# Eighteen loads cut from one input tensor of 128 rows instead of from twelve tensors

**Trace summary.** How to read it: one execution, slowest core, us unless ns; L and a number is a source line. 1 busy time by engine, 2 the same in 40 slices (tenths; PEclk the granted TensorE clock), 3 DMA queues, 4 the chain that set the end, 5 groups by cost and what they waited for, 6 DMA issues and landing times.

```text
span 106.6 us, 2214 instructions; the slowest of 8 cores (103.6 to 106.6 us)
## 1 busy us (share of the span) xinstructions
PE 97.9 (92%) x654; PEld 88.8 (83%) x654; DVE 78.2 (73%) x353; ACT 72.1 (68%) x197; POOL 62.6 (59%) x91
## 2 busy tenths in 40 slices
PE   6779699999999899999999894999999999999980
PEld 6667588788889899999898882988999999999940
DVE  0413799999999999996945999754875338769990
ACT  6054249842749848796999999859999969960000
POOL 4037139565949995580309952934999451879620
PEclk9999999999999999999999999679999999999999
DMA  2987999830000000000000000000000000000225
GB/s 54 229 241 235 336 286 228 286 129 8 0 0 6 0 6 3 0 0 0 0 6 0 0 0 0 0 0 3 0 9 0 0 0 0 6 0 0 78 111 205
DMA packets 3435, 6.57 MB, mean 62 GB/s; under 512 B 480, under 2 KB 1504, under 8 KB 3424
## 3 DMA queue, kind: packets, MB, share of 16 engines
q1 hardware_dynamic: 3424, 6.44, 19.9%
HBM read 5.39 MB, written 1.05 MB: 60 GB/s over the span
## 4 chain that ended last, share of the span: by engine, by line
PE 67%; DMA 8%; DVE 6%; ACT 5%; POOL 5%; issue 3%; SPq 2%; ACTq 1%; DVEq 0%; POOLq 0%
PE psum L834 61%; DMA raw<-in_wqk_dram 8%; PE psum L830 5%; POOL rstd L400 2%; DVE hT_lo L592 1%; POOL squares L389 1%; POOL xb L410 1%; DVE XA L623 1%; ACT H L427 1%; DVE XB L809 1%; ACTq L83 1%; POOL squares L391 1%; ACT tT L517 1%; ACT ea L506 1%; DVE vy L778 1%
## 5 line engine op out<-in xcount | busy, mean ns | idle before, releaser
L306 POOL TENSOR_TENSOR rstd<-var,minus_half 128x2 f32<-128x2 f32 x12 | 8.4, 699 | 15.2 <-DVE var L703 7.7
L592 DVE TENSOR_TENSOR hT_lo<-psum,hT_hi 128x512 fp32r<-128x512 f32 x16 | 10.9, 686 | 5.8 <-ACT hT_hi L440 3.5
L440 ACT ACTIVATE hT_hi<-psum 128x512 fp32r<-128x512 f32 x12 | 7.0, 603 | 3.9 <-PE psum L830 3.9
L834 PE MATMUL psum<-pw_lo,hidden_hi 128*128 128x258 f32 x32 | 9.5, 297 | 0.0
L834 PE MATMUL psum<-hT_lo,pw_hi 128*128 128x256 f32 x32 | 9.2, 288 | 0.2 <-DVE hT_lo L592 0.2
L834 PE MATMUL psum<-vy,eb 128*128 128x257 f32 x32 | 9.2, 414 | 0.0
L834 PE MATMUL psum<-pw_hi,hidden_lo 128*128 128x258 f32 x32 | 9.0, 283 | 0.0
L834 PE MATMUL psum<-pw_hi,hidden_hi 128*128 128x258 f32 x32 | 9.0, 282 | 0.0
L427 ACT ACTIVATE H<-XB,nmr,rstd 128x256 f32<-128x256 f32 x16 | 8.8, 602 | 0.4 <-DVE nmr L585 0.4
L834 PE MATMUL psum<-hT_hi,pw_hi 128*128 128x256 f32 x32 | 8.9, 278 | 0.0
L834 PE MATMUL psum<-hT_hi,pw_lo 128*128 128x256 f32 x32 | 8.9, 278 | 0.0
(11 more groups left out here) (172 smaller groups left out, 362.4 us busy)
## 6 DMA issues: line engine op xcount, KB each, us to landing
XA<-in_x_dram SPq DMA_DIRECT2D x4, 256.0 KB, 8.2
raw<-in_w_dram SPq DMA_DIRECT2D x2, 512.0 KB, 12.4
out_dram<-XA SPq DMA_DIRECT2D x4, 256.0 KB, 2.1
raw<-in_wqk_dram SPq DMA_DIRECT2D x1, 513.0 KB, 8.5
raw<-in_wqk_dram SPq DMA_DIRECT2D x1, 512.0 KB, 5.4
adjT<-in_adjT_dram SPq DMA_DIRECT2D x4, 128.0 KB, 7.6
wv<-in_wv_dram SPq DMA_DIRECT2D x2, 256.0 KB, 6.9
adj<-in_adj_dram SPq DMA_DIRECT2D x1, 512.0 KB, 10.5
```

The costliest lines, as they stand in the source:

```text
L306: gp.tensor_tensor(rstd[g][:, :], var[g][:, :], minus_half[:, :], ALU.pow).then_inc(s_rstd[l], 1)
L440: sc.activation(hT_hi[g][:, :, :, :], quarters(g, A), ACT.Copy).then_inc(s_hi[l], 1)
L592: v.tensor_tensor(hT_lo[g][:, :, :, :].rearrange("p c b n -> p (c b n)"), flat(g, A), hT_hi[g][:, :, :, :].bitcast(F32).rearrange("p c b n ...
L834: last = mm(dst, a, b, start=(i == 0), stop=(i == len(terms) - 1))
```

**Timings so far.**

| what | value |
|---|---|
| time, median of 3 runs | 108.41 us (107.96 to 108.79) |
| profiled execution | 108.36 us |
| its span, slowest core | 106.6 us (cores 103.6 to 106.6) |
| PE, PEld busy | 97.9 us (92%), 88.8 us (83%) |
| DVE, ACT, POOL busy | 78.2, 72.1, 62.6 us |
| HBM read, written | 5.39 MB, 1.05 MB |
| loads and stores: packets, MB, share of 16 engines | 3424, 6.44, 19.9% |
| chain that ended last | PE 67%, DMA 8%, DVE 6%, ACT 5%, POOL 5% |

**Task.**

```python
h = jnp.maximum(_layernorm(x, axis=-1), 0.0)
x = x + _L0_gnn_ref(h, adj, nodemask, L0_gnn_Wqk, L0_gnn_Wv)
# softmax over the nodes of (q . (adj @ (k * mask))) / 16, times v;  q, k, v = h @ weights
h = jnp.maximum(_layernorm(x, axis=-1), 0.0)
x = x + _L1_gnn_ref(h, adj, Wq_w, Wq_b, Wk_w, Wk_b, Wv_w, Wv_b)
# weight = adj * exp(query @ key.T), divided by its row sums, times value
h = jnp.maximum(_layernorm(x, axis=-1), 0.0)
x = x + _L2_gnn_ref(h, adj, L2_gnn_w, L2_gnn_a)
# A = exp(leaky(8 * tanh((s_i + s_j) / 8))) * adj, normalised;  A @ h @ w
h = jnp.maximum(_layernorm(x, axis=-1), 0.0)
x = x + _L3_gnn_ref(h, adj, W1, b1, gamma, beta, W2, b2)
# hypergraph convolution, relu, layer norm over 512, hypergraph convolution, plus h
```

**Patch.** The host joins all inputs of a core side by side into one tensor of 128 rows, in the order of the loads. A row has 10,522 floats (42,088 bytes). Each load reads its own columns from all 128 rows, so that what one partition gets from a load is still one piece, of the same size as before; but the pieces of neighbouring partitions, which lay one behind the other in HBM, are now 42,088 bytes apart, and they begin at other addresses. `rows` is stored 128 times, and its load is no longer a broadcast. The number, the order, the sizes and the destinations of the loads stay, and so does everything behind them.

```diff
+INPUTS = "x adj adjT cols wqk0 wv0 wqk1 wv1 w2 w31 w32 rows".split()
+LOADS = """
+    x0 wqk0 cols adjT0 wv0 wqk1 x1 adjT1 x2 adjT2 x3 adjT3 wv1 rows w2 adj w32 w31
+""".split()
...
-    NG, _, _, D = x.shape
+    NG, D = len(x), x[0].shape[2]
...
-            sp.dma_start(rows[:, :], rows_in.broadcast_to([P, rows_in.shape[1]])).then_inc(s_rows, 16)
+            sp.dma_start(rows[:, :], rows_in).then_inc(s_rows, 16)
...
-        "rows": np.concatenate([np.asarray(v) for v in (L1_gnn_Wv_b, L3_gnn_b2, L2_gnn_a)])[None, :],
+        "rows": np.tile(np.concatenate([np.asarray(v) for v in (L1_gnn_Wv_b, L3_gnn_b2, L2_gnn_a)]), (P, 1)),
...
+        shapes = {name: pieces[name].shape for name in LOADS}
+        in_maps.append({"in_all_dram": np.concatenate([pieces[name].reshape(P, -1) for name in LOADS], axis=1)})
...
-    args = [nc.dram_tensor(f"in_{n}_dram", a.shape, mybir.dt.from_np(a.dtype), kind="ExternalInput").ap()
-            for n, a in in_maps[0].items()]
+    whole = nc.dram_tensor("in_all_dram", in_maps[0]["in_all_dram"].shape, F32, kind="ExternalInput").ap()
+    views = {}
+    at = 0
+    for name in LOADS:
+        n = math.prod(shapes[name][1:])
+        axes = " ".join("abc"[:len(shapes[name]) - 1])
+        views[name] = whole[:, at:at + n].rearrange(f"p ({axes}) -> p {axes}", **dict(zip("abc", shapes[name][1:])))
+        at += n
+    args = [[views[f"{n}{g}"] for g in range(NG)] if n in ("x", "adjT") else views[n] for n in INPUTS]
```

More of the change, by code:

```diff
@@ L1 @@
+import math
 from contextlib import ExitStack
@@ L1071 @@
         mask = nodemask[mine]
-        in_maps.append({
-            "x": np.ascontiguousarray(x[mine].reshape(NG, PAIR, P, D).transpose(0, 2, 1, 3)),
+        nodes = x[mine].reshape(NG, PAIR, P, D).transpose(0, 2, 1, 3)
+        turned = adj[mine].reshape(NG, PAIR, P, P).transpose(0, 3, 1, 2)
+        pieces = {
             "adj": np.ascontiguousarray(adj[mine].reshape(NG, PAIR, P, P).transpose(2, 0, 1, 3)),
-            "adjT": np.ascontiguousarray(adj[mine].reshape(NG, PAIR, P, P).transpose(0, 3, 1, 2)),
             "cols": np.ascontiguousarray(np.concatenate([shared_cols, mask.T], axis=1)),
-        } | {k: np.ascontiguousarray(a) for k, a in shared.items()})
+        } | {f"x{g}": nodes[g] for g in range(NG)} | {f"adjT{g}": turned[g] for g in range(NG)} | shared
+        shapes = {name: pieces[name].shape for name in LOADS}
+        in_maps.append({"in_all_dram": np.concatenate([pieces[name].reshape(P, -1) for name in LOADS], axis=1)})
     nc = bacc.Bacc("TRN2", target_bir_lowering=False, num_devices=1)
-    args = [nc.dram_tensor(f"in_{n}_dram", a.shape, mybir.dt.from_np(a.dtype), kind="ExternalInput").ap()
-            for n, a in in_maps[0].items()]
+    whole = nc.dram_tensor("in_all_dram", in_maps[0]["in_all_dram"].shape, F32, kind="ExternalInput").ap()
[7 more added lines that the diff above has]
+    args = [[views[f"{n}{g}"] for g in range(NG)] if n in ("x", "adjT") else views[n] for n in INPUTS]
     out = nc.dram_tensor("out_dram", (NG, P, PAIR, D), F32, kind="ExternalOutput").ap()
     build(nc, *args, out)
-    results = run(nc, [{f"in_{n}_dram": a for n, a in m.items()} for m in in_maps],
+    results = run(nc, in_maps,
                   core_ids=list(range(CORES))).results
```

**Effect.** Slower: a run takes 0.75% more time than it did.

The changed kernel takes 108.94 us (median of 20 runs, 108.15 to 111.15) against 108.12 us for the kernel before (median of 20 runs, 107.31 to 111.27): a ratio of 1.0075, 95% interval 1.0049 to 1.0102. It is slower by about 0.8 us. The ratios, and the means over timed runs further down, leave out executions in a slower state of the chip.

The account below looks back on a forecast made before the run. The prediction took the early loads, through wqk0 and wqk1, to bound the kernel only at its start. Better spread and odd addresses, 0.4 us either way, would nearly cancel: likeliest a 0.1 us gain, 108.3 us, range 106.8 to 109.8 us.

Parts of the forecast that it names:

- The loads bound the kernel only at its start, through wqk0 and wqk1: At the start TensorE waits for loads; wqk1, 8.46 us from issue to landing at 11.51 us, is in the chain.
- A better spread and odd addresses nearly cancel: In the early loads: fewer HBM conflicts against unaligned, scattered pieces; 5% either way on 8.46 us moves the end 0.4 us.
- The early room: Loads ran at 203 GB/s in 3 to 6 us against 278 GB/s in 9 to 11.5 us, leaving room early.
- Each microsecond of landing reaches the end nearly whole: At the landings of wqk0 and wqk1: each microsecond moves the end nearly whole, as long as TensorE waits for it.
- The gain is capped, a loss is not: Much faster loads give back at most about 1.2 to 2 us; 10% slower cost 0.85 us, 20% cost 1.7 us.
- the way to the other side: Scattered, unaligned pieces slow early loads by a fifth: wqk1 lands 1.7 us later, end at 110.1 us; slower by over 1%: 0.26.
- The copies of rows don't matter for the time: The 128 copies add about 0.4 MB of HBM reads, but that load is issued after those TensorE awaits early.

**Why the prediction was wrong: the addresses cost more than expected, and a slow step of TensorE adds to it.**

The cause of the loss is where the pieces of the loads begin in HBM. The joined row of 42,088 bytes puts the 128 pieces of a load at odd addresses (multiples of 8 bytes). With padding that puts every load's columns at a multiple of 512 bytes, all else as in the changed kernel but for rows 920 bytes longer, the ratio to the kernel before was 0.9995 (0.9951 to 1.004) instead of 1.0075 (1.0049 to 1.0102); with separate tensors again, adjacent rows, and only 8 bytes of padding behind each row, it was 1.0072 (1.0028 to 1.0116). So neither the distance between pieces, nor the one tensor, nor the 128 copies of rows costs time.

Multiples of 64 bytes did not bring the landings back (wqk1 at 10.75 us against 10.26 us with multiples of 512), so the boundary that counts is coarser than 64 bytes. The Trainium skill, "DMA: Bandwidth & Descriptors", section "How a descriptor splits into AXI transactions", says that a read transaction must start on a 256-byte boundary, so that a descriptor that begins off it fetches bytes that it throws away. By it a 2 KB piece that begins off the boundary is read in 9 transactions instead of 8, an estimate from that page of an eighth more. These runs agree in direction; none of them tells 256 bytes from 512.

Point by point. The weights are loaded in two halves, wqk0 and wqk1; TensorE's step m0 needs the first and its step m1 the second.

- **The loads bound the kernel only at its start, through wqk0 and wqk1: right.** Once m1 has begun, the cores differ little: 57 of the 64 cores of eight traces, of both kernels and of all variants, need 93.6 to 94.8 us from there to the end, and the seven others, whose clock fell near 66 us, 95.0 to 95.6 us. The first 12 us decide.
- **A better spread and odd addresses nearly cancel: wrong, and this step decided the sign.** The prediction sized both at up to 5% of the wqk1 load's 8.46 us, 0.4 us. Odd addresses put the landing of wqk1 to 10.61 to 10.76 us in all five traces that have them wholly or in part, against 10.12 to 10.29 us in the three with round ones: about 0.5 us, or 7% of the 7.1 us from its issue at 3.05 us to its landing at 10.12 us. The spread gave nothing back: from 3 to 15 us a core loaded 272 GB/s with spread pieces at round addresses, 273 and 279 with adjacent ones, 267 with adjacent ones at odd addresses, and 247 to 255 with spread ones at odd addresses (means of the cores). The early room, read from the 203 GB/s of one core between 3 and 6 us, was not filled: over the cores that stretch gave 227 GB/s before and 201 GB/s with spread pieces at round addresses.
- **Each microsecond of landing reaches the end nearly whole: wrong, as the pace of TensorE is a second term, which the prediction lacked.** m0 takes 1.9 to 2.0 us at full pace and 2.9 to 3.8 us when TensorE runs at half pace for most of it, and where it and the step between m0 and m1 then end after wqk1 has landed, m1 begins later than the load would allow. m0 was slow on 6 of 16 cores with round addresses and on 24 of 32 with odd ones. On average over the cores m1 began at 10.6 us with round addresses (two traces) and at 11.4 us with odd ones (four): 0.5 us of these 0.8 us is the later landing, 0.3 us the wait for the step m0. The time is that of the slowest of eight cores, and there the second term weighs more: the latest core began m1 at 11.55 and 11.70 us in the two traces with round addresses and at 12.18 to 13.30 us in the four with odd ones. Four added warm-up products (matmuls whose result nobody reads, two ahead of TensorE's first step and two behind it) made m0 take 1.9 to 2.0 us on all cores; the latest core then began m1 at 11.76 us, and the changed kernel went from 1.008 to 1.0001 (0.9949 to 1.0054) of before, with wqk1 still landing at 10.61 us. The kernel before gained nothing from them (1.0027, 0.9979 to 1.0075). Over the timed runs the slowest core's span was 105.6 us before, 106.6 us changed and 105.8 us changed with the added products (means).
- **Why m0 is slow, which the prediction did not ask: only in part through a late wqk0.** On 10 of the 30 slow cores the step before m0 had run at full pace (0.74 to 0.77 us). On all ten m0 waited for wqk0, which landed at 7.02 us or later, and TensorE had stood idle for 1.8 to 2.4 us between its warm-up products and m0 (at most 1.9 us on the cores that kept full pace); nine of the ten have odd addresses. On the other 20, 5 of 16 cores with round addresses and 15 of 32 with odd ones, the step before m0 was slow too (1.08 to 1.09 us), and so was every warm-up product: TensorE had not yet reached full pace, and on 12 of them wqk0 had landed at least 0.2 us before m0 began. That odd addresses delay wqk0 itself isn't shown: its median landing was 6.24, 6.64 and 6.97 us in the traces with round ones and 6.66 to 7.02 us in those with odd ones. The timed runs do show more recorded falls with odd addresses: 1.8 to 2.6 cores a run have a mean clock below 0.99, against 1.1 to 1.5 with round ones.
- **The gain is capped, a loss is not: right in form.** The cap was read too high, though: the 0.8 us wait of the matmuls and the 1.2 us wait of the weight loads end at the same moment (11.55 us) and don't add up to 2 us. A fifth slower, the way to the other side that the prediction named, was far more than the 7% measured.
- **The copies of rows don't matter for the time: right**, by the run with round addresses, which has them. The 0.4 MB of added reads isn't in the profile, which counts 5.39 MB read before and after.

The predicted 108.3 us was a gain of 0.1 us on 108.41 us; the measured loss of 0.8 us has the other sign.

What stays open: how the 0.8 us of the slowest core divides between the direct wait for wqk1 and the slow m0. The added products took back the whole loss within an interval that allows half a per cent of direct loss, and in their one trace m1 still began 0.36 us later on average than in the kernel before with the same products (10.83 against 10.47 us), on the latest core 0.22 us earlier (11.76 against 11.98 us). Open too is why TensorE would more often not have reached full pace with odd addresses; 5 of 16 against 15 of 32 cores can be chance. The clock is recorded as fallen on some slow cores only (mean granted clock 0.57 in 8 to 12 us on core 0 of the changed kernel); on others m0 took 2.9 to 3.8 us at a recorded 1.00. And how the odd addresses delay a landing is not settled: a 2 KB piece took 107 ns before, 122 and 120 ns in two traces of the changed kernel and 113 ns joined at multiples of 512 bytes, but with adjacent pieces at odd addresses it took 108 ns and the rate in 6 to 12 us was 290 GB/s (280 before, 286 joined at multiples of 512), yet wqk1 came late (10.76 us).

**What to carry to other kernels.**

When inputs are packed into one tensor, pad each load's columns so that every piece begins at a round address (512 bytes was enough here, 64 was not): here that costs 920 bytes a row and takes away the whole loss. A load that is late by half a microsecond cost 0.8 us here, because a step of TensorE ahead of the wait ran at half pace on some cores. So look at the length of the first matmuls on all cores, from the warm-up products on, and not only at the wait itself. And read a change below 1% from all cores and several traces: here the two profiles of the slowest core had equal spans and an earlier wqk1 in the slower kernel, and the first two traces suggested that wqk0 was late by 0.7 us, which the other traces don't bear out.

**What the runs showed of the hardware that was not expected.**

- A load whose 128 partitions all read one row in HBM is slower than one that reads 128 copies of it. Between the landings of wv1 and of rows (384 KB) lay 2.1 and 1.6 us in the two traces with the one row (15.47 to 17.57 us before) and 1.1 to 1.4 us in the six with copies (15.18 to 16.24 us in the joined tensor with round addresses), medians of the cores.
- The spread of the pieces did not speed up the loads. The last load landed 1.7 us earlier in the joined tensor with round addresses (21.5 against 23.3 us), but 1.0 us of it is the copied rows: from 3 to 15 us the rates are 272 and 279 GB/s, and from 15 to 20 us, when rows is loaded, 343 against 252 GB/s (302 to 314 with copies at odd addresses, spread or adjacent).
- A group of matmuls can run at half pace while the record of the granted clock says 1.00. On core 1 of the kernel before, m0 took 3.73 us in this window (the same eight matmuls took 1.99 us on core 4). The record says 1.00 from the start there, while all 16 warm-up matmuls took 421 ns or more; the same matmuls took 275 ns on core 0 from the fourteenth on:

```profile
6.65 3.73 PE L834 MATMUL psum<-raw 128*128 128x256 f32 x8
...
6.00:10.40 4.40, 4.40 (x13) 3.46 (x13) 1.10 (x5) 1.25 (x3) 1.87 (x4) 1.00 0.75 240
```
